# Expert blocks of a mixture-of-experts kernel: next rows turned two gate steps earlier, rounding moved ahead of the next Gelu

## The chip, the cores and the metric

One core of a Trainium2 chip runs the whole program. The metric is the time of one execution on the device in microseconds (us); less is better.

## The reference

A post-layernorm transformer layer on x [2, 2048, 256]: attention with 16 heads and relative positions, then a mixture of experts. Only the second half matters here:

```python
probs = softmax(x @ router_w.T)                    # 8 experts, the best 2 of each token are used
gates_e = token_probs of the chosen experts, 0 elsewhere
for each expert e:                                  # D = 256, F = 1024
    y = gelu(x @ wg[e].T + wg_b[e])
    h = y * (x @ w1[e].T + w1_b[e])
    out += (h @ w2[e].T + w2_b[e]) * gates_e[e]
x = layernorm(x + out)
```

## The kernel before

The stages run one after the other: projection, attention, norm and router logits, routing, experts, combination. Routing gives every token two slots in a buffer of rows that is sorted by expert and cut into blocks of 256 rows; each expert has its own whole number of blocks, known only at run time, so every engine runs a loop over the 8 experts (four pairs, an even and an odd one, `par` 0 and 1) and in it a loop over the blocks `lo` to `hi` of the expert. Each engine's instruction order is written out by hand; semaphores with running counts tie the engines.

Values that go through TensorE (PE) are split into two float16 halves, a high one (the rounded value) and a low one (what the rounding left), and each product is three matmuls (`HALVES`).

One block, engine by engine, with FT = 8 steps f:

- SyncE loads the rows of a block into `xin`, one block ahead, once the earlier rows are turned, and stores the result `yout`.
- PE: `gate_up(f)` makes the gate and the up product of 128 hidden features, 12 matmuls of 256 columns into `gu` (4 buffers). `down_product(f)` is 6 matmuls that add the features of step f to `ye_ps`. Order: gates 0, 1, 2, then down 0, gate 3, down 1, ..., gate 7, down 5; then `turn_x`, 4 transposes of the next block's rows into `xe_ps` (L1270), then downs 6 and 7. `gate_up(0)` of the next block waits for `x_low`, that both halves of its rows are written.
- ScalarE (ACT): for each step the Gelu (L1333), and behind the Gelu of step f the rounded value `hh` high of step f-1 (L1338). Last of all `turned_high` (L1318), the high half of the next rows.
- VectorE (DVE): for each step the product `hid` (L1387, "mul"), and behind the mul of step f the low half of `hh` of step f-1 (L1392, "sub"). Then `turned_low` (L1366), then `yout` (L1397), which waits for the last down.
- GpSimd (POOL): as soon as an expert's last down is done, it splits the weights of the expert after the next one to run: three casts (L1354) and three subtractions (L1358) of 128x2048. ScalarE issues the loads of weights at the start of each expert, and VectorE copies the expert's biases to `bcur` (L1379), for which the first Gelu waits.

Below, gate f, Gelu f, mul f, copy f (L1338), sub f (L1392) and down f stand for these instructions of step f.

Of the kernel before, what the change touches and what calls it, by code (L numbers as in the profile page):

```python
# [29 lines left out]
ALU = mybir.AluOpType  # L30
ACT = mybir.ActivationFunctionType
# [7 lines left out]
FT = F // P  # L39
# [1143 lines left out]
def stage_experts(nc, d, g, w, bounds):  # L1183
# [4 lines left out]
    with ExitStack() as ctx:  # L1188
        def sb(name, shape, dt):
            return ctx.enter_context(nc.sbuf_tensor(name, shape, dt))  # L1190

        def sem(name):
            return ctx.enter_context(nc.semaphore(name))
# [9 lines left out]
        hid = sb("hid", [P, 4, BLK], F32)  # L1203
        hh = sb("hh", [P, FT, 2, BLK], F16)
# [12 lines left out]
        hidden = sem("e_hidden")  # L1217
        h_high = sem("e_h_high")
        h_low = sem("e_h_low")
        down = sem("e_down")  # L1220
# [8 lines left out]
        def span(eng, e):  # L1229
            lo = eng.value_load(bounds[0:1, bass.ds(e, 1)], min_val=0, max_val=NBLK - 1)  # L1230
            hi = eng.value_load(bounds[0:1, bass.ds(e + E, 1)], min_val=1, max_val=NBLK)
            return lo, hi
# [29 lines left out]
        @block.tensor  # L1262
        def _(pe):
            def turn_x(blk):

                pe.wait_ge(x_in, blk * 16 + 16)
                pe.wait_ge(x_low, blk + 1)
                for i in range(2):
                    for ct in range(CT):
                        last = nc.tensor.transpose(x_ps[:, ct, i * P:(i + 1) * P], xin[:, i, ct * P:(ct + 1) * P], ident[:, :])  # L1270
                last.then_inc(x_turned, 1)

            def gate_up(blk, f, par):
                if f == 0:
                    pe.wait_ge(x_low, blk + 2)
                pe.wait_ge(hidden, blk * FT + f + 1)
                for n in range(2):
                    for ct in range(CT):
                        for k, (wp, xp) in enumerate(HALVES):
                            at = ct * F + f * P  # L1280
                            last = nc.tensor.matmul(gu[:, f % 4, n, :], wh[:, par, n, wp, at:at + P], xh[:, xp, ct, :],  # L1281
                                                    start=(ct == 0 and k == 0), stop=(ct == CT - 1 and k == 2),
                                                    skip_group_check=True)
                last.then_inc(gu_ready, 1)

            def down_product(blk, f, par):
                pe.wait_ge(h_low, blk * FT + f + 1)
                if f == 0:
                    pe.wait_ge(y_ready, blk + 1)
                for i in range(2):  # L1290
                    for k, (wp, hp) in enumerate(HALVES):
                        last = nc.tensor.matmul(y_ps[:, i, :], hh[:, f, hp, i * P:(i + 1) * P],  # L1292
                                                wh[:, par, 2, wp, f * C:(f + 1) * C],
                                                start=(f == 0 and i == 0 and k == 0), stop=(f == FT - 1 and k == 2),
                                                skip_group_check=True)
                last.then_inc(down, 1)

            pe.wait_ge(const_in, 64)
            turn_x(0)
            with pe.Fori(0, E // 2) as pair:  # L1300
                for par in range(2):
                    lo, hi = span(pe, pair * 2 + par)
                    pe.wait_ge(w_low, pair * 2 + (par + 1))
                    pe.sem_inc(passed, 1)
                    with pe.Fori(lo, hi) as blk:
                        for f in range(FT):
                            gate_up(blk, f, par)
                            if f >= 2:
                                down_product(blk, f - 2, par)
                        turn_x(blk + 1)  # L1310
                        down_product(blk, FT - 2, par)
                        down_product(blk, FT - 1, par)

        @block.scalar
        def _(act):
            def turned_high(blk):
                act.wait_ge(x_turned, blk + 1)
                nc.scalar.activation(xh[:, 0], x_ps[:, :, :], ACT.Copy).then_inc(x_high, 1)  # L1318

            turned_high(0)  # L1320
            with act.Fori(0, E // 2) as pair:
                for par in range(2):
                    e = pair * 2 + par
                    lo, hi = span(act, e)

                    act.wait_ge(w_low, e + 1)
                    load_weights(act, d, w, (e + 2) % E, par)
                    act.wait_ge(biases, e + 1)
                    with act.Fori(lo, hi) as blk:
                        for f in range(FT + 1):  # L1330
                            if f < FT:
                                act.wait_ge(gu_ready, blk * FT + f + 1)
                                nc.scalar.activation(act_out[:, f % 4, :], gu[:, f % 4, 0, :], ACT.Gelu,  # L1333
                                                     bias=bcur[:, par, 0, f:f + 1]).then_inc(gated, 1)
                            if f >= 1:
                                act.wait_ge(hidden, blk * FT + (f - 1) + 1 + 4)
                                act.wait_ge(down, blk * FT + (f - 1) + 1)
                                nc.scalar.activation(hh[:, f - 1, 0, :], hid[:, (f - 1) % 4, :], ACT.Copy).then_inc(h_high, 1)  # L1338
                        turned_high(blk + 1)
            for par in range(2):  # L1340
                act.wait_ge(w_in[par], 48 * (E // 2 + 1))

# [19 lines left out]
        @block.vector  # L1362
        def _(dve):
            def turned_low(blk):
                dve.wait_ge(x_high, blk + 1)
                nc.vector.tensor_tensor(xh[:, 1], x_ps[:, :, :], xh[:, 0], ALU.subtract).then_inc(x_low, 1)  # L1366

            dve.sem_inc(x_low, 1)
            dve.sem_inc(hidden, 4)
            dve.sem_inc(down, 8)  # L1370
            dve.sem_inc(y_ready, 1)
            dve.sem_inc(y_out, 16)
            dve.wait_ge(const_in, 64)
            turned_low(0)
            with dve.Fori(0, E // 2) as pair:
                for par in range(2):
                    e = pair * 2 + par
                    lo, hi = span(dve, e)
                    nc.vector.tensor_copy(bcur[:, par], ball[:, :, bass.ds(e, 1), :].rearrange("p k a f -> p k (a f)")  # L1379
                                          ).then_inc(biases, 1)  # L1380
                    dve.wait_ge(biases, e + 1)
                    dve.sem_inc(passed, 1)
                    with dve.Fori(lo, hi) as blk:
                        for f in range(FT + 1):
                            if f < FT:
                                dve.wait_ge(gated, blk * FT + f + 1)
                                nc.vector.scalar_tensor_tensor(  # L1387
                                    out=hid[:, f % 4, :], in0=gu[:, f % 4, 1, :], scalar=bcur[:, par, 1, f:f + 1],
                                    in1=act_out[:, f % 4, :], op0=ALU.add, op1=ALU.mult).then_inc(hidden, 1)
                            if f >= 1:  # L1390
                                dve.wait_ge(h_high, blk * FT + (f - 1) + 1)
                                nc.vector.tensor_tensor(hh[:, f - 1, 1, :], hid[:, (f - 1) % 4, :], hh[:, f - 1, 0, :],  # L1392
                                                        ALU.subtract).then_inc(h_low, 1)
                        turned_low(blk + 1)
                        dve.wait_ge(down, blk * FT + FT + 8)
                        dve.wait_ge(y_out, blk * 16 + 16)
                        nc.vector.tensor_tensor(yout[:, :, :], y_ps[:, :, :],  # L1397
                                                b2[:, bass.ds(e, 1), :].to_broadcast([P, 2, C]), ALU.add).then_inc(y_ready, 1)
# [161 lines left out]
```

## Time and profile before

| | |
|---|---|
| median of 3 runs | 2918.26 us (2914.14 to 2919.91) |
| profiled execution, span | 2925.4 us |
| PE / DVE / ACT / POOL busy in the span | 85% / 71% / 50% / 33% |
| expert blocks, in time | about 2115 to 2826 us |

The profiled execution is one of its own; its span is 7.1 us (0.24%) above the median of the timed runs, and no other time of it is given. Names in a row are the program's: `out<-in`. A duration of a group of matmuls written x12 runs from the first one's start to the last one's modelled end; one matmul is 0.27 us from start to end, and several overlap. An instruction of DVE or ACT can likewise begin a little before the one ahead of it has ended.

### The profile page before, as it was taken

The page shows a single profiled execution, that of the slowest core. Times are in us where ns is not written, and L with a number is a line of the kernel's source. Part 1 is how long each engine was busy: PE and PEld are TensorE (multiplying, and loading weights), DVE is VectorE, ACT ScalarE, POOL GpSimd, SP SyncE. Part 2 cuts the span into 40 slices and gives each one's busy share as a digit, 9 for nine tenths or more (in the row PEclk, how much of TensorE's full clock was granted, in tenths as well). Part 3 has the DMA queues.
Part 4 walks back from the last instruction along what each step waited for, and adds up shares of the span by engine and source line. Part 5 has one row for each costly group of instructions (what it writes and reads, how often), then busy time and mean ns, then how long its engine had stood idle before and what let it go on. Part 6 is the DMA issues. An engine that isn't in the chain of part 4 may idle for free. (4 is left out here: it accounts for less than half of the span.)

```text
span 2925.4 us, 58048 instructions
## 1 busy us (share of the span) xinstructions
PE 2472.7 (85%) x18000; PEld 1297.9 (44%) x18001; DVE 2088.7 (71%) x4374; ACT 1476.7 (50%) x1931; POOL 970.1 (33%) x988
## 2 busy tenths in 40 slices
PE   5739999999999999999999999981098888898860
PEld 2303433433334333343433434261077777787750
DVE  4549998998998989989989999353045555545546
ACT  3303666666666666666666666721043433434320
POOL 5513423424333242332423424333702222202226
PEclk9857999999999999999999999995599999999985
DMA  9995111111111111120110110023311221202214
GB/s 216 215 152 201 24 38 35 34 33 32 33 37 35 26 46 23 26 54 15 34 46 15 41 39 1 1 65 128 102 66 68 72 72 65 72 29 72 72 51 143
DMA packets 170448, 184.80 MB, mean 63 GB/s; under 512 B 26344, under 2 KB 152424, under 8 KB 170088
## 3 DMA queue, kind: packets, MB, share of 16 engines
q1 hardware_dynamic: 140408, 116.08, 16.7%
q10 hardware_dynamic: 20064, 35.92, 4.0%
q0 software_dynamic: 9744, 29.89, 3.0%
q8 instruction: 123, 2.02, 0.3%
q14 instruction: 109, 0.89, 0.1%
HBM read 120.87 MB, written 60.56 MB: 62 GB/s over the span
## 5 line engine op out<-in xcount | busy, mean ns | idle before, releaser
L762 DVE TENSOR_REDUCE part<-mx_ps 128x1 f32<-128x512 f32 (+1 forms) x2048 | 1240.3, 650 | 131.9 <-PE mx_ps L535 105.0
L706 ACT ACTIVATE prob<-sc_ps 128x1024 f32<-128x1024 f32 x1024 | 992.0, 1021 | 464.7 <-PE sc_ps L560 275.7
L535 PE MATMUL mx_ps<-kmax,qop 96*128 96x512 f16 (+3 forms) x2400 | 710.7, 349 | 52.5 <-DMA qop<-scratch_qs 48.4
L572 PE MATMUL acc<-prob,vals 128*32 128x512 f32 x4096 | 545.5, 605 | 6.0 <-POOL prob L832 6.0
L535 PEld LDWEIGHTS mx_ps<-kmax,qop 96*128 96x128 f16 x2400 | 210.1, 98 | 595.6 <-DVE part L762 330.8
L1281 PE MATMUL gu<-xh,half 128*128 128x256 f16 x3552 | 437.6, 278 | 12.6 <-issue 11.0
L804 POOL TENSOR_SCALAR_AFFINE_SELECT prob<-prob 128x256 f32<-128x256 f32 x256 | 104.5, 408 | 1008.0 <-ACT prob L706 1008.0
L1281 PEld LDWEIGHTS gu<-xh,half 128*128 128x128 f16 x3552 | 351.1, 100 | 66.4 <-issue 20.6
L560 PE MATMUL sc_ps<-qop,kexp 97*128 97x512 f16 (+3 forms) x1280 | 360.3, 347 | 3.9 <-ACT joint L706 0.8
L1387 DVE SCALAR_TENSOR_TENSOR hid<-gu,bcur,act_out 128x256 f32<-128x256 f32 x296 | 142.5, 483 | 297.6 <-ACT act_out L1333 297.6
L1333 ACT ACTIVATE act_out<-gu,bcur 128x256 f32<-128x256 f32 x296 | 140.0, 474 | 400.8 <-PE gu L1281 400.7
L557 PE MATMUL sc_ps<-qop,kexp 97*128 97x512 f16 (+3 forms) x1152 | 327.1, 347 | 4.9 <-ACT prob L706 4.5
L766 DVE CUSTOM_DVE_ANT_0 masked<-mx_ps,mask 128x384 f32<-128x384 f32 x512 | 281.0, 549 | 21.5 <-PE mx_ps L540 21.5
L1292 PE MATMUL ye_ps<-half,hh 128*128 128x256 f16 x1776 | 242.8, 277 | 60.2 <-DVE hh L1392 59.9
L1292 PEld LDWEIGHTS ye_ps<-half,hh 128*128 128x128 f16 x1776 | 168.2, 99 | 105.7 <-DVE hh L1392 50.2
L1354 POOL CAST half<-raw 128x2048 f16<-128x2048 f32 x24 | 44.5, 1895 | 505.4 <-PE ye_ps L1292 496.0
L706 ACT ACTIVATE joint<-sc_ps 128x1024 f32<-128x1024 f32 x128 | 124.8, 1022 | 165.9 <-PE sc_ps L565 165.0
L1392 DVE TENSOR_TENSOR hh<-hid,hh 128x256 f16<-128x256 f32 x296 | 195.5, 660 | 6.0 <-ACT hh L1338 3.6
L832 POOL TENSOR_TENSOR prob<-prob,joint 128x256 f32<-128x256 f32 x256 | 185.8, 726 | 21.4
L540 PE MATMUL mx_ps<-kmax,qop 96*128 96x128 f16 x1536 | 175.1, 224 | 2.0
L540 PEld LDWEIGHTS mx_ps<-kmax,qop 96*128 96x128 f16 x1536 | 112.4, 99 | 139.3 <-DVE part L762 116.7
L804 POOL TENSOR_SCALAR_AFFINE_SELECT joint<-joint 128x1024 f32<-128x1024 f32 x128 | 137.5, 1096 | 69.3 <-ACT joint L706 68.8
(136 smaller groups left out, 1957.4 us busy)
## 6 DMA issues: line engine op xcount, KB each, us to landing
qop<-scratch_qs SPq DMA_DIRECT2D x480, 64.0 KB, 2.3
raw<-in_w ACTq DMA_DIRECT2D x20, 1024.0 KB, 9.8
scratch_xs<-zero POOLq DMA_DIRECT2D x21, 512.0 KB, 12.4
raw<-in_wg ACTq DMA_DIRECT2D x10, 1024.0 KB, 5.1
xin<-scratch_xs SPq DMA_DIRECT2D x39, 256.0 KB, 2.7
scratch_ys<-yout SPq DMA_DIRECT2D x37, 256.0 KB, 2.2
scratch_qs<-stg SPq DMA_DIRECT2D x16, 512.0 KB, 7.1
scratch_vs<-vst SPq DMA_DIRECT2D x32, 256.0 KB, 8.2
```

Source lines behind the costliest of these rows:

```text
L535: last = nc.tensor.matmul(bank[:, col:col + width], q(cls), kmax[0:NSPLIT, h, run[0] * P:run[0] * P + width], start=True, stop=True, skip_ ...
L540: last = nc.tensor.matmul(bank[:, n * P:(n + 1) * P], q(cls), kmax[0:NSPLIT, h, T * P:(T + 1) * P], start=(n == 0), stop=(n == 2), skip_gr ...
L557: last = nc.tensor.matmul(out[:, 0:split], k(t), q(HIGH, 0, split), start=True, stop=True, skip_group_check=True)
L560: last = nc.tensor.matmul(out[:, split:CH], k(t), q(LOW, split, CH), start=True, stop=True, skip_group_check=True)
L572: last = nc.tensor.matmul(acc[32 * h:32 * h + 32, :], vals[:, key_block(c, step), h, :], prob[:, (2 * step + h // 2) % NP, h % 2, :], star ...
L706: nc.scalar.activation(into, sc_ps[:, pair, :, :], ACT.Exp, scale=SCALE).then_inc(exped, 1)
L762: nc.vector.reduce_max(into, mx_ps[:, pos % NM, 0:width], AX).then_inc(slot_free, 1)
L766: nc.vector.tensor_tensor_reduce(out=masked[:, :], in0=mx_ps[:, pos % NM, 0:3 * P], in1=mask[:, :], scale=1.0, scalar=2 * NEG, op0=ALU.add ...
L804: return nc.gpsimd.affine_select(out=tile, in_=tile, pattern=blocks + [[-sign, P]], compare_op=op, fill=0.0, base=0, channel_multiplier=sign)
L1281: last = nc.tensor.matmul(gu[:, f % 4, n, :], wh[:, par, n, wp, at:at + P], xh[:, xp, ct, :], start=(ct == 0 and k == 0), stop=(ct == CT - ...
L1292: last = nc.tensor.matmul(y_ps[:, i, :], hh[:, f, hp, i * P:(i + 1) * P], wh[:, par, 2, wp, f * C:(f + 1) * C], start=(f == 0 and i == 0 a ...
L1392: nc.vector.tensor_tensor(hh[:, f - 1, 1, :], hid[:, (f - 1) % 4, :], hh[:, f - 1, 0, :], ALU.subtract).then_inc(h_low, 1)
```

## The change

In the PE program the 4 transposes of the next block's rows move from behind gate 7 and down 5 to behind gate 5 and down 3. In the ACT and the DVE program the copy and the sub of step f-1 move from behind to ahead of the Gelu and the mul of step f, and the split of the next rows (`turned_high`, `turned_low`) moves from behind the last copy and sub to directly behind the last Gelu and mul, ahead of copy 7 and sub 7. No operation is added or removed.

```diff
@@ PE
                             gate_up(blk, f, par)
                             if f >= 2:
                                 down_product(blk, f - 2, par)
-                        turn_x(blk + 1)
+                            if f == FT - 3:
+                                turn_x(blk + 1)
                         down_product(blk, FT - 2, par)
                         down_product(blk, FT - 1, par)
@@ ACT
                         for f in range(FT + 1):
+                            if f >= 1:
+                                act.wait_ge(hidden, blk * FT + (f - 1) + 1 + 4)
+                                act.wait_ge(down, blk * FT + (f - 1) + 1)
+                                nc.scalar.activation(hh[:, f - 1, 0, :], hid[:, (f - 1) % 4, :], ACT.Copy).then_inc(h_high, 1)
                             if f < FT:
                                 act.wait_ge(gu_ready, blk * FT + f + 1)
                                 nc.scalar.activation(act_out[:, f % 4, :], gu[:, f % 4, 0, :], ACT.Gelu,
                                                      bias=bcur[:, par, 0, f:f + 1]).then_inc(gated, 1)
-                            if f >= 1:
-                                ... (the same copy)
-                        turned_high(blk + 1)
+                            if f == FT - 1:
+                                turned_high(blk + 1)
@@ DVE
                         for f in range(FT + 1):
+                            if f >= 1:
+                                dve.wait_ge(h_high, blk * FT + (f - 1) + 1)
+                                nc.vector.tensor_tensor(hh[:, f - 1, 1, :], hid[:, (f - 1) % 4, :], hh[:, f - 1, 0, :],
+                                                        ALU.subtract).then_inc(h_low, 1)
                             if f < FT:
                                 dve.wait_ge(gated, blk * FT + f + 1)
                                 nc.vector.scalar_tensor_tensor(
                                     out=hid[:, f % 4, :], in0=gu[:, f % 4, 1, :], scalar=bcur[:, par, 1, f:f + 1],
                                     in1=act_out[:, f % 4, :], op0=ALU.add, op1=ALU.mult).then_inc(hidden, 1)
-                            if f >= 1:
-                                ... (the same sub)
-                        turned_low(blk + 1)
+                            if f == FT - 1:
+                                turned_low(blk + 1)
                         dve.wait_ge(down, blk * FT + FT + 8)
```

## Rows read from the trace of the kernel before

**Rows 1.** The head of the page.
```profile
span 2925.4 us, 58048 instructions
```

**Rows 2.** The tile `xe_ps`: ACT's group (durations min/median/max in ns, first and last start).
```profile
L1318 ACT ACTIVATE xh<-xe_ps x38: 578/579/597, 2116.6 to 2824.1; 128x512 f16<-128x512 f32 x38
```

**Rows 3.** Windows of two blocks: busy times, then granted PE clock, DMA share, GB/s.
```profile
2392.01:2409.11 17.10, 16.59 (x150) 14.31 (x149) 8.00 (x18) 6.83 (x17) 0.00 (x0) 1.00 0.11 32
...
2350.60:2375.00 24.40, 19.98 (x149) 15.44 (x150) 18.26 (x18) 6.83 (x17) 16.96 (x6) 0.86 0.39 141
```

**Rows 4.** Timeline of PE, one block: start, us, operation, [idle before, releaser].
```profile
2392.01 4.10 PE L1281 MATMUL gu<-xh,half 128*128 128x256 f16 x36
...
2396.29 0.83 PE L1292 MATMUL ye_ps<-half,hh 128*128 128x256 f16 x6 [0.18 <-DVE hh L1392]
...
2406.12 0.82 PE L1292 MATMUL ye_ps<-half,hh 128*128 128x256 f16 x6
...
2406.78 0.60 PE L1270 MATMUL xe_ps<-idente,xin 128*128 128x128 f32 x4
...
2407.70 1.49 PE L1292 MATMUL ye_ps<-half,hh 128*128 128x256 f16 x12 [0.33 <-DVE hh L1392]
...
2409.11 4.10 PE L1281 MATMUL gu<-xh,half 128*128 128x256 f16 x36
```

**Rows 5.** Timeline of ACT and DVE at the start of that block.
```profile
2393.53 0.47 ACT L1333 ACTIVATE act_out<-gu,bcur 128x256 f32<-128x256 f32 x1 [2.38 <-PE gu L1281]
...
2394.84 0.47 ACT L1333 ACTIVATE act_out<-gu,bcur 128x256 f32<-128x256 f32 x1 [0.84 <-PE gu L1281]
2395.21 0.41 ACT L1338 ACTIVATE hh<-hid 128x256 f16<-128x256 f32 x1
...
2395.74 0.41 DVE L1392 TENSOR_TENSOR hh<-hid,hh 128x256 f16<-128x256 f32 x1
```

**Rows 6.** Timeline of ACT and DVE at the end of that block.
```profile
2406.32 0.47 ACT L1333 ACTIVATE act_out<-gu,bcur 128x256 f32<-128x256 f32 x1 [1.19 <-PE gu L1281]
...
2406.83 0.48 DVE L1387 SCALAR_TENSOR_TENSOR hid<-gu,bcur,act_out 128x256 f32<-128x256 f32 x1 [1.15 <-ACT act_out L1333]
...
2407.35 0.42 ACT L1338 ACTIVATE hh<-hid 128x256 f16<-128x256 f32 x1 [0.25 <-DVE hid L1387]
...
2407.67 0.58 ACT L1318 ACTIVATE xh<-xe_ps 128x512 f16<-128x512 f32 x1
...
2407.80 0.43 DVE L1392 TENSOR_TENSOR hh<-hid,hh 128x256 f16<-128x256 f32 x1 [0.15 <-ACT hh L1338]
...
2408.28 0.69 DVE L1366 TENSOR_TENSOR xh<-xe_ps,xh 128x512 f16<-128x512 f32 x1
```

**Rows 7.** Timeline where an odd expert begins, and its first block.
```profile
2347.72 1.48 PE L1292 MATMUL ye_ps<-half,hh 128*128 128x256 f16 x12 [0.33 <-DVE hh L1392]
...
2349.47 5.57 POOL L1354 CAST half<-raw 128x2048 f16<-128x2048 f32 x3 [60.87 <-PE ye_ps L1292]
...
2350.60 4.10 PE L1281 MATMUL gu<-xh,half 128*128 128x256 f16 x36 [1.39 <-issue]
2351.16 0.22 DVE L1379 COPY bcur<-ball 128x16 f32 x1 [1.02 <-issue]
...
2355.12 12.52 POOL L1358 TENSOR_TENSOR half<-raw,half 128x2048 f16<-128x2048 f32 x3
...
2355.65 3.87 DVE L1392 TENSOR_TENSOR hh<-hid,hh 128x256 f16<-128x256 f32 x1
...
2367.98 0.83 PE L1292 MATMUL ye_ps<-half,hh 128*128 128x256 f16 x6 [0.38 <-DVE hh L1392]
```

**Rows 8.** Timeline: an even expert begins (DVE), and ACT behind its first block.
```profile
2272.48 1.76 DVE L1379 COPY bcur<-ball 128x16 f32 x1 [1.31 <-issue]
...
2296.99 1.28 ACT L1333 ACT_TABLE_LOAD   x1
```

**Rows 9.** Timeline: two gate steps of first blocks.
```profile
2368.64 1.47 PE L1281 MATMUL gu<-xh,half 128*128 128x256 f16 x12
...
2559.49 2.62 PE L1281 MATMUL gu<-xh,half 128*128 128x256 f16 x12
```

**Rows 10.** The tile `half`'s POOL group, from the answer on line 1354.
```profile
L1354 POOL CAST half<-raw x24: 1890/1897/1898, 2109.1 to 2735.4; 128x2048 f16<-128x2048 f32 x24
```

More of the change, by code:

```diff
@@ L1334, in _ @@
                                                      bias=bcur[:, par, 0, f:f + 1]).then_inc(gated, 1)
-                            if f >= 1:
-                                act.wait_ge(hidden, blk * FT + (f - 1) + 1 + 4)
-                                act.wait_ge(down, blk * FT + (f - 1) + 1)
-                                nc.scalar.activation(hh[:, f - 1, 0, :], hid[:, (f - 1) % 4, :], ACT.Copy).then_inc(h_high, 1)
-                        turned_high(blk + 1)
+                            if f == FT - 1:
+                                turned_high(blk + 1)
             for par in range(2):
@@ L1389, in _ @@
                                     in1=act_out[:, f % 4, :], op0=ALU.add, op1=ALU.mult).then_inc(hidden, 1)
-                            if f >= 1:
-                                dve.wait_ge(h_high, blk * FT + (f - 1) + 1)
-                                nc.vector.tensor_tensor(hh[:, f - 1, 1, :], hid[:, (f - 1) % 4, :], hh[:, f - 1, 0, :],
-                                                        ALU.subtract).then_inc(h_low, 1)
-                        turned_low(blk + 1)
+                            if f == FT - 1:
+                                turned_low(blk + 1)
                         dve.wait_ge(down, blk * FT + FT + 8)
```

## The prediction

> **What bounds the kernel now.** The page first: only the expert blocks are touched by the change, and their splits of rows run from 2116.6 to 2824.1 us, 38 of them, one ahead of all blocks and one in each of 37 blocks [rows 1, 2]. The stages before and after stand as they are. The windows of single blocks come next, since the page's busy shares are means over unlike stages. Most blocks are copies of each other: 17.10 us long, PE busy 16.59 of them, at a granted clock of 1.00, the upper of its two levels, 2.4 GHz; the first block of each expert is longer, 24.40 us from its first gate to the next block's, at a mean of 0.86, with POOL at work beside it [rows 3]. POOL's group says 24 casts, three for each of 8 experts [rows 10], so 8 blocks are of the long kind and 29 of the short one. PE sets the pace of the short ones, and what matters is where it stands still.
>
> The timeline of PE shows two such places and their causes [rows 4]. I call the start of gate 0 (2392.01) zero of the block. Six matmuls of a down take 0.66 (2406.12 to 2406.78), so one is issued every 0.109 us, and 36 of them, gates 0 to 2, end at 3.93. Down 0 starts at 4.28: 0.35 late, released by sub 0. At the end, down 5 starts at 2406.12, which I call zero of the tail; the transposes follow at 0.66 and down 6 at 1.58, released by sub 6, though the transposes were issued by 1.10. The next gate 0 comes at 2.99. The reader is to see in these rows that the transposes now stand in time in which PE would wait anyhow.
>
> **Part 1: copy and sub ahead of the next Gelu and mul, start of a block.** Now copy 0 starts at 3.20, behind Gelu 1 (2.83), for which it waits though mul 0 was long done, and sub 0 at 3.73 [rows 5]. In the new order copy 0 hangs on mul 0 alone. Spacings from the tail's rows: Gelu to mul 0.51, mul start to copy 0.52, copy start to sub 0.45 [rows 6]. Gelu 0 at 1.52, mul 0 at 2.03, copy 0 at 2.55, sub 0 at 3.00, its end at 3.42, down 0 free to start 0.06 later, before 3.93. The wait of 0.35 goes. Gelu 1, due at 2.83, starts behind copy 0 at about 2.9, which nothing on PE feels: its gate buffer is needed again at gate 5. In the following steps PE needs 1.97 a step, and ACT's ring Gelu, mul, copy is 1.03 plus a copy of 0.41, so no new wait arises. Worth -0.35 in each of the 29 short blocks, -10.2 us. In the 8 long blocks sub 0 is not free to run: in them a sub beside a POOL subtraction takes 3.87 us instead of 0.41 and ends when that one of POOL's three (12.52 together) ends [rows 7]. One sub gets through per POOL instruction in either order, as sub f+1 asks for its turn at the earliest about 1.0 us (mul 0.40, copy, sub) after sub f has ended, well inside the next 4.2. So the downs there start when they start now: 0.
>
> **Part 2: the transposes.** Four of them take 0.60 with the last one's 0.27, so three spacings are 0.33, and the four cost 4 x 0.109 = 0.44 of PE's time [rows 4]. Behind down 3 PE does not wait in a short block; gate 6 simply starts later. In the long ones down 3 follows the last blocked sub (2367.98) and no wait follows it, so there too they are on the path [rows 7]. Their cover, the wait for sub 6, is gone or rather left empty: +0.44 x 37 = +16.3 us. Above, they cost 0.47 if the change between number types takes the 0.03 by which their weight load is longer than its spacing: +1.1 more. Below, they can't cost less than the issue, unless PE waits at gate 6 or down 4, which has its place among the rivals. SyncE's load of further rows, released by the transposes, comes some 2 us sooner, into a DMA share of 0.11 [rows 3], and its store waits for `yout` as now: 0.
>
> **Part 3: the tail.** Now, with down 5 at 0: Gelu 7 at 0.20, mul 7 at 0.71, copy 7 at 1.23, the high half of the rows at 1.55, sub 7 at 1.68, the low half at 2.16 to 2.85, gate 0 at 2.99 [rows 4, 6]. In the new order sub 6 is old, so down 6 follows down 5 at 0.66 and ends at 1.31. ACT: Gelu 7 at 0.20, the high half 0.37 behind it (the spacing of Gelu 1 and copy 0 in [rows 5]) at 0.57 to 1.15, copy 7 at 1.23 to 1.65. DVE: mul 7 at 0.71, the low half at 1.18 to 1.87, and sub 7, queued behind it, at 1.80 if the overlap is that of mul and the next operation (0.08), at 1.87 if there is none. It ends at 2.21 to 2.30, down 7 starts at 2.26 to 2.35 and takes 0.66. PE stands still for 1.0 us between downs 6 and 7. The next gate 0 no longer waits for the low half, only for its turn: 2.92 to 3.05; I take 2.96, near the lower end because the rows show the overlap everywhere. Against 2.99 that is -0.03 (from -0.07 to +0.06) at 29 inner ends of blocks, -0.9 us (-2.0 to +1.7). So what splitting the rows first gives, having the low half early, is given back as sub 7 waits for it: down 7 takes the place of gate 0 as the thing that is late.
>
> **Part 4: ends of experts.** At these 8 ends PE's next gate comes 1.6 us behind down 7 for `issue`, its loop's end and the reading of bounds [rows 7], so the low half never mattered. What counts is when the wait of down 7 is passed: now at sub 7's end, 2.11, then at 2.21. +0.1 x 8 = +0.8 us (0 to +1.6). POOL, `yout` and the biases hang on down 7 and shift with it. The table load of 1.28 in front of Gelu 0 in blocks of even experts stands in ACT's idle time [rows 8], and copy 7 ends before it can be missed: with 1.4 us to spare, 0.
>
> **The sum.** -10.2 + 16.3 - 0.9 + 0.8 = +6.0 us, of which a short block gets -0.35 + 0.44 - 0.03 = +0.06, 17.16 instead of 17.10. The profiled execution would have a span of 2925.4 + 6.0 = 2931.4, and the median 2918.3 + 6.0 = 2924.3 us. The bounds of these terms alone give +4 to +9. One cost is not in the rows as a rule: of the first blocks of odd experts, one has a gate step of 2.62 in the lower clock, where PE's pace counts, and others 1.47 at the same place [rows 9]. What falls at the lower level may shift with a new phase, by some 1.2 us a step, down by one or up by three such steps: -1.2 to +3.6.
>
> **Rivals.**
> *A, faster: the subs gain a turn on POOL.* In the first block of an odd expert POOL's third cast starts about 3.7 us behind its first (two thirds of 5.57), at 2353.2, gate 0 plus 2.6 [rows 7]. I have sub 0 ask at 3.0. Were it there by 2.6 it would slip in between two casts, every later sub would be one POOL instruction earlier, and down 3 would start up to 4.2 us sooner: 4 x -4.2 = -16.8, in sum -11, 2907 us. Against it stands a miss of 0.4 us in a chain whose links the rows give to 0.02. For it, that the new order asks 0.7 sooner than the old. The Trainium skill, page "SBUF — State Buffer", section "Who interferes with whom", has the two engines hold a shared pair of ports one at a time, whichever begins first keeping it for its whole instruction; by that rule too the order of arrival alone decides, and the trace agrees with the hold (3.87 us).
> *B, slower: the biases miss a gap.* At an odd expert the copy of biases starts 1.69 us behind POOL's first cast and takes 0.22; at an even one it takes 1.76, held for a whole further cast [rows 7, 8]. The odd one makes it by under 0.2 us. If the DVE program's end, now with sub 7 in front, brings it that much later, Gelu 0 of four experts starts about 1.3 us later: +5.2, in sum +11, 2929.5 us. Against it: both hang on down 7.
> *C, slower: the clock.* PE's pauses in a short block are gathered into one of 1.0 us. If that brought the lower level for one gate step after each, at the 1.2 us that such a step costs more [rows 9]: 37 x 1.2 = +44, 2968 us. Against it: the pause of 1.4 to 1.6 us at an expert's start is followed by 36 matmuls in 4.10, full speed [rows 7]. The Trainium skill, page "TensorE: Matmul & The Clock Gate", section "A second HAM failure mode: psum-queue depth-cycling", tells of small pauses between groups of matmuls that bring the clock down again and again; by that rule C would be the result, and the trace speaks against it.
> *D: the transposes are hidden all the same,* because PE waits at down 4 or gate 6 for something that I hold to be early: half of them or more, -8 to -16, in sum -2 to -10, about 2912 us. The steady steps show no idle time in front of these, so nothing speaks for it.
>
> **How the numbers follow.** The forecast has 0.76, A 0.06, B 0.08, C 0.03, D 0.07. 0.2% is 5.8 us, about what a measurement can tell from no change. My sum lies on that line, so the forecast's 0.76 goes 0.39 to slower and 0.37 to the same; with B and C slower has 0.50; D gives 0.03 to the same and 0.04 to faster, which with A has 0.10. The range: the terms' bounds with the clock's, +3 to +13, and on the lower side the small end of D and the scatter of the runs shown (3 us to either side): 2916 to 2931.5. It leaves out A, C and the far half of D.
>
> **What would show it.** In the profile of the changed kernel: down 0 directly behind gate 2, no idle time; transposes behind down 3; idle time of about 1.0 us in front of down 7, released by sub 7, and none in front of down 6; short blocks of 17.16 (17.12 to 17.25); sub 0 in first blocks still ending with POOL's instruction; 24 casts and one sub to each of POOL's. A short block under 17.05 would say that part 2 or 3 is wrong, one over 17.3 that the tail is longer or the clock is not at its upper level. First blocks shorter by 4 us would be A; a copy of biases of over 1 us at an odd expert, B.

## The result and the profile after

The changed kernel takes 2922.86 us (median of 20 runs, 2916.22 to 2934.30), the kernel before 2918.20 (median of 20, 2911.78 to 2921.56). The ratio is 1.0019, 95% interval 1.0010 to 1.0027: slower by 4.7 us, surely more than nothing and just inside the 0.2% that the prediction drew as its line. Forecast were 2924.3 us.

The profiled execution has a span of 2927.6 us against 2925.4 [rows 1]. This difference can't be read as the change's: gate 0 of the first block starts at 2109.9 us in it and at 2118.2 in the one before, though nothing ahead of the expert blocks was changed. Over all profiles shown here, two more of the kernel before among them, this start lies anywhere between 2101 and 2118. So the blocks themselves have to be compared. I measure them from the first weight load of gate 0 to that of the next block's gate 0; the sum of 36 such stretches is 690.3 us before and 700.3 after, and 690.2 and 691.7 in two further profiles of before, 696.9 in a second one of after.

The windows of one short and one long block after (the long one is the first block of an odd expert, and one of those that were about 2 us longer than their kind, see e10 to e12), with the columns of [rows 3]:

```profile
2387.87:2405.00 17.13, 16.33 (x150) 14.44 (x148) 8.44 (x18) 7.39 (x17) 0.00 (x0) 1.00 0.10 31
2187.14:2213.53 26.39, 21.23 (x149) 16.54 (x150) 16.36 (x18) 7.17 (x17) 16.88 (x6) 0.81 0.37 136
```

A short block has 17.13 us instead of 17.10, at full clock. PE in the end of one short block and in the next one (timeline, columns as in [rows 4]):

```profile
2384.93 1.47 PE L1292 MATMUL ye_ps<-half,hh 128*128 128x256 f16 x12
...
2387.20 0.83 PE L1292 MATMUL ye_ps<-half,hh 128*128 128x256 f16 x6 [0.80 <-DVE hh L1389]
...
2387.87 4.09 PE L1281 MATMUL gu<-xh,half 128*128 128x256 f16 x36
...
2391.80 0.82 PE L1292 MATMUL ye_ps<-half,hh 128*128 128x256 f16 x6
...
2398.35 0.60 PE L1270 MATMUL xe_ps<-idente,xin 128*128 128x128 f32 x4
...
2398.79 1.47 PE L1281 MATMUL gu<-xh,half 128*128 128x256 f16 x12
```

Down 0 starts 3.93 behind gate 0, with no idle time: in [rows 4] it was 4.28, 0.18 of it shown as a wait for sub 0. The transposes hold PE from 2398.35 to 2398.79, 0.44. Downs 5 and 6 run as one group from 2384.93, with no wait; down 7 waits for sub 7 and starts 2.27 behind down 5, and the next gate 0 follows at 2.94 (2.99 before).

ACT and DVE in that tail, beside [rows 6] (zero is down 5 at 2384.93):

```profile
2385.13 0.47 ACT L1338 ACTIVATE act_out<-gu,bcur 128x256 f32<-128x256 f32 x1 [0.52 <-PE gu L1281]
2385.50 0.59 ACT L1319 ACTIVATE xh<-xe_ps 128x512 f16<-128x512 f32 x1
2385.64 0.48 DVE L1393 SCALAR_TENSOR_TENSOR hid<-gu,bcur,act_out 128x256 f32<-128x256 f32 x1 [0.57 <-ACT act_out L1338]
2386.12 0.69 DVE L1368 TENSOR_TENSOR xh<-xe_ps,xh 128x512 f16<-128x512 f32 x1
2386.16 0.42 ACT L1335 ACTIVATE hh<-hid 128x256 f16<-128x256 f32 x1
2386.73 0.42 DVE L1389 TENSOR_TENSOR hh<-hid,hh 128x256 f16<-128x256 f32 x1
```

Read from the top: the high half of the rows follows Gelu 7 at 0.57, the low half starts at 1.19, and sub 7, whose copy was done at 1.65, stands behind it until 1.80. Those 0.12 us between 1.68 and 1.80 are what down 7 waits longer.

And at the start of a block, beside [rows 5]:

```profile
2389.38 0.47 ACT L1338 ACTIVATE act_out<-gu,bcur 128x256 f32<-128x256 f32 x1 [2.81 <-PE gu L1281]
...
2390.41 0.42 ACT L1335 ACTIVATE hh<-hid 128x256 f16<-128x256 f32 x1 [0.55 <-DVE hid L1393]
2390.73 0.46 ACT L1338 ACTIVATE act_out<-gu,bcur 128x256 f32<-128x256 f32 x1
2390.86 0.43 DVE L1389 TENSOR_TENSOR hh<-hid,hh 128x256 f16<-128x256 f32 x1 [0.48 <-ACT hh L1335]
```

Copy 0 is ahead of Gelu 1, and sub 0 starts 2.99 behind gate 0 (3.73 before).

The first block of an odd expert, beside [rows 7]:

```profile
2344.90 5.56 POOL L1356 CAST half<-raw 128x2048 f16<-128x2048 f32 x3 [61.44 <-PE ye_ps L1292]
...
2346.10 4.10 PE L1281 MATMUL gu<-xh,half 128*128 128x256 f16 x36 [1.46 <-issue]
2346.61 0.21 DVE L1381 COPY bcur<-ball 128x16 f32 x1 [1.03 <-issue]
...
2349.09 1.65 DVE L1389 TENSOR_TENSOR hh<-hid,hh 128x256 f16<-128x256 f32 x1 [0.48 <-ACT hh L1335]
...
2351.62 3.33 DVE L1389 TENSOR_TENSOR hh<-hid,hh 128x256 f16<-128x256 f32 x1 [0.48 <-ACT hh L1335]
...
2363.42 0.83 PE L1292 MATMUL ye_ps<-half,hh 128*128 128x256 f16 x6 [2.06 <-DVE hh L1389]
```

Sub 0 asks 0.7 us sooner than before and gains nothing: it takes 1.65 and ends 0.28 behind the third cast, as the later subs end 0.28 behind POOL's subtractions. Those ask about 0.9 us behind the end of the one before and take 3.33 instead of 3.87, until the same end. Down 3 starts 17.32 behind gate 0; it was 17.38. The biases still make their gap (0.21).

Where the blocks' time went, each kind taken from the trace:

| stretch, gate 0 to gate 0 | before | after | times |
|---|---|---|---|
| short block inside an expert | 17.10 | 17.13 | 21 |
| last block of an expert, with the passage to the next | 18.57 to 18.99 | 18.81 to 19.29 | 7 |
| first block, even expert | 25.8 | 26.0 | 3 |
| first block, odd expert | 24.3 | 24.5 to 24.6 | 4 |
| first block, even or odd, when longer | 26.0 to 26.2 | 26.2 to 26.45; 28.0 | see below |

The column "times" counts places among the 36 stretches, leaving out the very first block; the last row is of blocks at the same places that came out longer. A long block is 24.3 us, not the 24.40 of the prediction: its window in [rows 3] ends 0.09 behind the next block's first matmul.

21 x 0.03 + 7 x 0.27 + 7 x 0.22 = +4.1 us: nearly the +4.7 of the timed runs. The rest of the profile's +10 is in three first blocks that were about 2 us longer still, and 0.5 in the very first one.

This table counts from first weight load to first weight load. In the changed kernel gate 0 of a block inside an expert has its first weights loaded about 0.1 us ahead of its first matmul, and gate 0 of an expert's first block does not. So this way of measuring takes 0.1 from a first block and gives it to a last one. From first matmul to first matmul the change costs 0.03 in a short block, 0.18 to 0.21 in a last one and 0.30 to 0.33 in a first one of ordinary length.

### The profile page after: what moved, and what is told of

Its sections match the earlier page's. It is cut to its first block and busy times, and to the rows that moved or that the text cites. A ratio compares the mean times of both kernels' runs of the same rounds, so it can differ in the third digit from the quotient of the medians.

```text
span 2927.6 us, 58048 instructions
## 1 busy us (share of the span) xinstructions
PE 2468.3 (84%) x18000; PEld 1303.1 (45%) x18001; DVE 2098.5 (72%) x4374; ACT 1495.8 (51%) x1931; POOL 969.1 (33%) x988
## 5 line engine op out<-in xcount | busy, mean ns | idle before, releaser
L1335 ACT ACTIVATE hh<-hid 128x256 f16<-128x256 f32 x296 | 123.4, 417 | 209.0 <-DVE hid L1393 206.6
```

## The experiments

All times below are ratios to the kernel before on the same chip. "Short" is the short block of the profile.

| kernel | median us | ratio (95%) | short us |
|---|---|---|---|
| e1 rounding ahead only | 2905.23 | 0.9955 (0.9943 to 0.9967) | 16.75 |
| e2 transposes and split only | 2943.33 | 1.0089 (1.0076 to 1.0102) | 17.79 |
| e3 transposes only | 2933.65 | 1.0056 (1.0041 to 1.0071) | 17.53 |
| e4 rounding and transposes | 2927.61 | 1.0035 (1.0022 to 1.0048) | 17.18 |
| e5 change, sub 7 first | 2922.53 | 1.0012 (1.0003 to 1.0021) | 17.03 |
| e6 transposes behind gate 7 | 2903.70 | 0.9945 (0.9931 to 0.9959) | 16.60 |
| e7 before, POOL in pieces | 2872.62 | 0.9847 (0.9834 to 0.9861) | 17.10 |
| e8 e6 and POOL in pieces | 2842.11 | 0.9741 (0.9727 to 0.9754) | 16.60 |
| e9 change, POOL in pieces | 2874.35 | 0.9849 (0.9830 to 0.9869) | 17.13 |

**e1: the rounding alone.** ACT and DVE loops as in the change, but the other two parts undone:

```diff
-                            if f == FT - 3:
-                                turn_x(blk + 1)
+                        turn_x(blk + 1)
-                            if f == FT - 1:
-                                turned_high(blk + 1)
+                        turned_high(blk + 1)
                             (turned_low likewise)
```

> Copy and sub ahead of the next Gelu and mul as in the change; transposes behind down 5 and split of rows behind sub 7 as before. Theory of the chain: the wait of 0.35 us before down 0 goes, the tail still ends at 2.99 us behind down 5 (the low half of the rows ends at 2.85 as before), the transposes stand in a wait again: short blocks 16.75 us, 29 of them, in sum -10 us against the kernel before, about 2908 us, ratio 0.9965. Rival (the rounding itself delays Gelus, or the clock falls in the first blocks): short blocks 17.0 or more, and no change or slower.

Measured: 0.9955, 13 us faster, short blocks of 16.75 as worked out, last blocks 0.36 shorter (18.25 for 18.61 behind an even expert). The ordinary first blocks gain less than 0.1 (24.2 and 25.7). The timeline of PE in a short block:

```profile
2376.76 4.10 PE L1281 MATMUL gu<-xh,half 128*128 128x256 f16 x36
...
2391.18 0.60 PE L1270 MATMUL xe_ps<-idente,xin 128*128 128x128 f32 x4
...
2392.68 0.83 PE L1292 MATMUL ye_ps<-half,hh 128*128 128x256 f16 x6 [0.25 <-DVE hh L1387]
```

The transposes stand ahead of down 6, and down 7 is 2.15 behind down 5 (2390.53), held by sub 7. This one part of the change gains 0.35 us a block, and the other two take it back.

**e2: the other two parts without it.** Copy and sub stand behind the next Gelu and mul as before; `turn_x` at `f == FT - 3`, `turned_high` and `turned_low` at `f == FT - 1` as in the change.

> Transposes behind down 3 and split directly behind the last step's operations as in the change, but copy and sub behind the next Gelu and mul as before. Theory of the chain: wait before down 0 of 0.35 stays, transposes cost 0.44, and the tail has ACT in the order Gelu 7, copy 6, high half, copy 7 and DVE mul 7, sub 6, low half, sub 7: low half 1.5 to 2.2 us behind down 5, sub 7 ends at 2.55, down 7 at 2.6, next gate 3.3: short blocks 17.8 to 17.9, in sum about +25 us, 2943 us, ratio 1.0085. Rival (an early split helps by itself, since the next gate no longer waits for the low half): short blocks 17.5 or less, at most +12 us.

Measured: 1.0089, short blocks 17.79. The early split does not help by itself: in the old order the rows' halves stand in front of copy 7 and sub 7, which come later already, and the tail grows by 0.25 beside the transposes' 0.44.

**e3: only the transposes moved.**

```diff
-                        turn_x(blk + 1)
+                            if f == FT - 3:
+                                turn_x(blk + 1)
```

> Only the four transposes moved, behind down 3; all else as before. Theory: they fill a wait where they are now, so moving them costs all of their 0.44 us per block: short blocks 17.54, 37 x 0.44 = +16 us, about 2934.5 us, ratio 1.0056. Rival (transposes hidden at the new place too, or the tail shortens as PE reaches down 6 sooner): short blocks 17.10 to 17.2 and ratio within 1.002.

Measured: 1.0056, short blocks 17.53. In the timeline of PE the wait ahead of down 6 has grown from 0.33 to 0.76:

```profile
2398.97 0.60 PE L1270 MATMUL xe_ps<-idente,xin 128*128 128x128 f32 x4
2399.41 1.47 PE L1281 MATMUL gu<-xh,half 128*128 128x256 f16 x12
...
2404.27 1.48 PE L1292 MATMUL ye_ps<-half,hh 128*128 128x256 f16 x12 [0.76 <-DVE hh L1393]
```

This is the dearest part of the change, priced alone: 0.43 a block, all of it paid. The rival that the transposes are hidden at either place falls.

**e4: the change without the early split.** `turned_high` and `turned_low` behind copy 7 and sub 7 as before, the rest as in the change.

> The change without its third part: copy and sub ahead, transposes behind down 3, but the split of the rows behind copy 7 and sub 7 as before. Theory: -0.35 + 0.44 and a tail of 2.99, so short blocks 17.19, which is 0.06 more than the change has (17.13); in sum +6.5 us for the parts against the kernel before, about 2924.5 us, ratio 1.002. Rival (splitting early is what makes the change lose or what saves it): more than 0.3 us a block away from the change to either side, 10 us or more.

Measured: 1.0035, short blocks 17.18. Against the change's 17.13 the early split is worth 0.05, near the 0.06 that was expected. The whole is 3 us dearer than expected: 1.002 lies just below the interval, which starts at 1.0022.

**e5: sub 7 ahead of the low half.**

```diff
-                            if f == FT - 1:
-                                turned_low(blk + 1)
+                        turned_low(blk + 1)
```

> The change with one thing turned round: on DVE sub 7 stands ahead of the low half of the next rows again (ACT keeps the high half ahead of copy 7). Theory: sub 7 starts behind copy 7 at 1.68 us of the tail instead of 1.80, down 7 starts at 2.15 instead of 2.27, the low half is done at 2.7 and is missed by nobody: short blocks 17.02, 0.11 less than the change, over 37 blocks -4 us, about 2919 us, ratio 1.000. Rival (order on DVE means nothing, as down 7 is held by ACT or by PE's queue): 17.13 and 1.0015 to 1.002.

Measured: short blocks 17.03, 0.10 less than the change, so the queue place on DVE is what held down 7. The timeline of DVE and PE shows it (zero is 2400.39, down 5):

```profile
2402.07 0.43 DVE L1389 TENSOR_TENSOR hh<-hid,hh 128x256 f16<-128x256 f32 x1 [0.48 <-ACT hh L1335]
2402.41 0.68 DVE L1368 TENSOR_TENSOR xh<-xe_ps,xh 128x512 f16<-128x512 f32 x1
2402.55 0.83 PE L1292 MATMUL ye_ps<-half,hh 128*128 128x256 f16 x6 [0.69 <-DVE hh L1389]
2403.23 1.04 PE L1281 MATMUL gu<-xh,half 128*128 128x256 f16 x8
```

Sub 7 starts at 1.68, down 7 at 2.16, and gate 0 at 2.84. The timed runs can't tell it from the change (1.0012 against 1.0019), and the expected 1.000 lies just outside the interval: the mechanism is shown by the trace alone, and its gain of 4 us is not found in the time. Its profile has all three even experts' first blocks at 27.7 to 27.9 us, of which more below; whether the gain went there is not shown.

**e6: the transposes where PE has time.** Directly behind gate 7, ahead of down 5, with ACT as in the change and DVE as in e5:

```diff
                             gate_up(blk, f, par)
+                            if f == FT - 1:
+                                turn_x(blk + 1)
                             if f >= 2:
                                 down_product(blk, f - 2, par)
-                        turn_x(blk + 1)
```

> Copy and sub ahead of the next Gelu and mul; transposes directly behind gate 7, ahead of down 5; ACT: Gelu 7, high half, copy 7; DVE: mul 7, sub 7, low half. Theory: the transposes are done early enough for the high half to stand in ACT's idle time behind Gelu 7 and still lie in PE's wait; counted from the end of gate 7, down 7 runs 2.15 to 2.81 and the low half is ready at 2.7 to 2.8, so gate 0 comes at 2.85 to 2.9 instead of 2.99: short blocks 16.60 to 16.65, in sum about -15 us against the kernel before, 2903 us, ratio 0.995. Rival (the transposes cost their 0.44 here as behind down 3): short blocks 17.05, about -1 us.

Measured: 0.9945, 13.8 us faster than before and 19 faster than the change; short blocks 16.60.

```profile
2392.53 0.60 PE L1270 MATMUL xe_ps<-idente,xin 128*128 128x128 f32 x4
...
2392.96 1.47 PE L1292 MATMUL ye_ps<-half,hh 128*128 128x256 f16 x12
2393.16 0.60 ACT L1319 ACTIVATE xh<-xe_ps 128x512 f16<-128x512 f32 x1
...
2394.68 0.83 PE L1292 MATMUL ye_ps<-half,hh 128*128 128x256 f16 x6 [0.25 <-DVE hh L1389]
2395.36 0.83 PE L1281 MATMUL gu<-xh,half 128*128 128x256 f16 x6
```

From the end of gate 7 (2392.53) down 7 is at 2.15 and gate 0 at 2.83 (2395.36). PE's wait in the tail is filled with the transposes again, and the high half still stands in ACT's idle time. The timed runs can't tell e6 from e1 (0.9945, 0.9955); in the trace its short blocks are 0.15 shorter.

**e7: POOL's subtractions in four pieces each, on the kernel before.**

```diff
                     for n in range(3):
-                        last = nc.gpsimd.tensor_tensor(wh[:, 1 - par, n, 1, :], raw[:, 1 - par, n, :],
-                                                       wh[:, 1 - par, n, 0, :], ALU.subtract)
+                        for c in range(0, CT * F, 512):
+                            last = nc.gpsimd.tensor_tensor(wh[:, 1 - par, n, 1, c:c + 512], raw[:, 1 - par, n, c:c + 512],
+                                                           wh[:, 1 - par, n, 0, c:c + 512], ALU.subtract)
```

> The kernel before; only POOL's three subtractions of 128x2048 per expert are cut into four pieces of 512 columns each. Theory (a sub waits for the POOL instruction that runs, not for POOL's work): each wait falls from up to 3.9 us to about 1 us, PE keeps its pace of 1.97 us a step but for the biases' and casts' waits: first blocks of odd experts 24.3 to about 18, of even ones 25.8 to about 20, in sum some -45 us, about 2872 us, ratio 0.984. With it the lower clock in first blocks goes too. Rival (DVE gets the ports only when POOL's whole series is over, or the pieces cost POOL so much that nothing is won): first blocks of 24 us or more as before, ratio 0.998 or more.

Measured: 0.9847, 45 us faster; first blocks 19.0 (odd) and 19.9 (even). A sub now takes 0.97 where it took 3.87 [rows 7], beside POOL pieces of 1.22 us each (mean of eight); the other subs in such a block take 0.42 to 1.40. The mul beside them takes what it always does:

```profile
2324.01 9.75 POOL L1359 TENSOR_TENSOR half<-raw,half 128x512 f16<-128x512 f32 x8
2324.14 0.49 DVE L1388 SCALAR_TENSOR_TENSOR hid<-gu,bcur,act_out 128x256 f32<-128x256 f32 x1
...
2324.54 0.97 DVE L1393 TENSOR_TENSOR hh<-hid,hh 128x256 f16<-128x256 f32 x1
```

So the first blocks were long because a sub waits for the POOL instruction that is running, not for POOL's work as such. The granted clock, too, no longer falls in the seven first blocks behind the very first. That is not where most of the gain comes from: before, an odd expert's first block took 24.28 without a stretch at the lower level and 24.31 with one. The holds are also why the change's earlier asking brought nothing there.

**e8: e6 with POOL's casts and subtractions in pieces of 512 columns.**

> The kernel with transposes directly behind gate 7 (see its run), and POOL's casts and subtractions both cut into pieces of 512 columns. Theory: both gains add: -15 us, and first blocks without POOL's long holds, in which the wait of 0.35 before down 0 is gone as well: odd ones 17, even ones 19; in sum -65 us, about 2855 us, ratio 0.978. Rival (the gains overlap, as POOL's series then reaches further into the block and costs a wait at each sub): not under 2870 us.

Measured: 0.9741, 2842.11 us, 75 us less than the kernel before and 13 under the 2855 that I expected. The gain is more than the 14 us of e6 and the 45 of e7 together. The first blocks are down to 16.84 (odd) and 17.5 (even), from 19.0 and 19.9 in e7. What of this is due to cutting the casts, which e7 left whole, and what to e6's order, was not run apart. The window of an odd one, PE busy 16.33 of 16.80 at full clock, POOL at work all through:

```profile
2315.10:2331.90 16.80, 16.33 (x149) 14.23 (x150) 10.34 (x18) 7.46 (x17) 16.72 (x19) 1.00 0.59 213
```

This is the fastest version of all.

**e9: the change with e7's pieces.** The edit is that of e7, on the changed kernel.

> The changed kernel with POOL's three subtractions cut into four pieces each, to set beside the kernel before with the same cut (2872.6 us, first blocks of 19.0 and 19.9, hardly a matmul at the lower clock). Theory: with the clock out of the way the change costs what its chains say: short blocks 17.13 against 17.10, ends of experts +0.25, first blocks +0.1 to +0.3: +3 to +5 us, 2875 to 2878 us. Rival (the change's loss comes from more gate steps at the lower clock in first blocks): within 1.5 us of 2872.6.

Measured: 2874.35 us, 0.9849 against e7's 0.9847. This is between the two expectations, and the intervals (0.9830 to 0.9869) hold both. In the profiles, from the second block's gate on, the change costs 1.7 us: +0.03 in short blocks, +0.28 in last ones, -0.1 in first ones. Beside e7 its loss is too small to time.

**e10, e11, e12: before twice and after once more, profiled only.**

> The kernel before, profiled again. Theory (which gate steps of a first block fall at the lower clock is chance): the first blocks of experts, 24.3 or 25.8 in the first profile, show one to three of eight that are longer by about 1.9 us. Rival (the two kernels differ in it by their order): at most one such block, as in the first profile.

> The kernel before, profiled a third time; as the run ahead of it: theory one to three of eight first blocks longer by about 1.9 us, rival at most one.

> The changed kernel, profiled again. Short blocks 17.13 by either theory. Theory (chance): another set of first blocks is longer than in the first profile, where three of eight were longer by 1.9 to 2.2 us. Rival (the order brings it): the same ones, three or more.

Each profile has seven first blocks behind the very first. Those longer than their kind by 1.6 to 2.0 us were one, two and three in the three profiles of before (a second, e10, a third, e11), and four and two in the two of after (e12 the second). So e10 and e11 came out as the theory has it; the two in e12 are both among the first profile's four, which is neither "another set" nor "three or more". Two profiles of one kernel differ in it, so the order of instructions does not fix which blocks are longer. That chance alone does it is not shown, and the other runs speak against that: with the transposes where they were (before three times, e1) 7 of 28 were longer, all of odd experts; with the transposes earlier (after twice, e2 to e6) 29 of 49, ten of them of even experts. In e7, e8 and e9, with POOL in pieces, none was. Why stays open.

The clock shows one more difference. Gates 0 to 2 of an expert's first block, 4.10 us at the upper level, took 5.4 to 7.0 in some experts:

```profile
2187.14 5.77 PE L1281 MATMUL gu<-xh,half 128*128 128x256 f16 x36 [1.49 <-issue]
```

Leaving the very first expert out, this came in 14 of 42 experts in the profiles of the change, e12, e2, e4, e5 and e9, and in none of 56 in those of before (three), e1, e3, e6, e7 and e8. The six have in common a wait of 0.7 to 0.8 us in the tail (0.80 ahead of down 7 in the rows above; in e2 0.76 ahead of down 6 and 0.17 ahead of down 7), then six matmuls, and then the 1.4 to 1.9 us at the expert's start. In before, e1, e6, e7 and e8 the wait in the tail is 0.33 at most. e3 has the same 0.76 with twelve matmuls behind it, and none in its seven. At even experts the longer blocks go with it: in the change, e12, e2, e4 and e5, seven of the nine even first blocks that began this way were longer, at 27.7 to 28.3, and none of the other six was. It is not the only way to a longer block, as e3 (27.9, twice) and e6 (27.2) have such blocks without it. In e9 it made no visible difference (18.87 beside 18.86 to 18.91), and at odd experts a longer block that began so was about as long as one that did not (26.3 beside 26.2 in the change).

## Why the prediction came out as it did

**Start of a block, -0.35: right.** Down 0 at 3.93 and sub 0 at 2.99 as put; e1 gives the term alone. That first blocks get next to nothing from it (less than 0.1 in e1, put at 0) was right too, for the reason given: one sub per POOL instruction, which e7 confirms by making the instructions shorter.

**Transposes, +0.44: right.** 2398.35 to 2398.79, and e3 pays 0.43 a block.

**Tail, -0.03: right in mechanism, -0.05 in size.** Down 7 at 2.27 (2.26), next gate at 2.94 (2.96); e5 shows that sub 7's place in the queue is the whole of the 0.1 that could be had. With it a short block got +0.03 where +0.06 was put. The upper bound of 3.05 for the next gate is 0.04 more than its own terms, 2.35 + 0.66, and with it the terms' upper ends add up to +10.5, not +9; the measured +4.7 is below both.

**Passages between experts, +0.1: right.** A last block was to get +0.09 from the first two terms and +0.1 from the later sub 7, about +0.19. It grew by 0.18 to 0.21 from matmul to matmul. (The 0.23 to 0.31 from weight load to weight load hold 0.1 of the way of measuring.)

**First blocks, +0.41: too high.** They were given the transposes' 0.44 and the tail's -0.03. The ordinary ones grew by 0.30 to 0.33 from matmul to matmul (an odd one from 24.31 to 24.64). 0.06 of the difference is that everything that POOL holds comes 0.06 earlier relative to gate 0, down 3 at 17.32 instead of 17.38, for which the prediction put 0; the rest is the tail's 0.02.

Both misses go the same way: 0.03 in 21 short blocks and about 0.09 in 8 first ones are some 1.3 us, and +6.0 less 1.3 is the +4.7 that was timed (2.9 to 7.8 by the interval). That it meets to the tenth is luck: the sum is the small difference of two terms of 10 and 16 us, and the longer first blocks, which the sum has only in its range (-1.2 to +3.6 us for the clock), took more than that in the first profile, about 5 us.

**The rivals.** A (a sub slips in between the casts) fell: it asked at 2.99, as worked out, and the cast had begun. B fell: the biases' copy takes 0.21. D fell by e3. C, the clock, fell as I had put it: short blocks run at 1.00 after every pause. My reason against it, that the pause at an expert's start is followed by full speed, does not hold when a wait of 0.7 to 0.8 us comes just ahead of that pause, as the 5.77 row shows. The rule of the Trainium skill, page "TensorE: Matmul & The Clock Gate", section "A second HAM failure mode: psum-queue depth-cycling", that small pauses between groups of matmuls can bring the clock down, thus fits what is seen at this place in a third of the cases, and not what is seen inside an expert, where the granted clock stays at 1.00.

## What to carry to other kernels

Before an operation is moved "out of the way", look whether it stands in a wait: the transposes filled one, and moved to a full stretch of the same engine they cost their whole 0.44 us per block. When a chain of small steps over two engines feeds the next group of matmuls, let the step that finishes old values go ahead of the one that starts new ones (0.35 us a block here, for a change of order alone), and put last in the queue whatever nobody waits for yet. And the larger sum stood elsewhere: each long subtraction on POOL held up one of VectorE's subs, whose two inputs lie in SBUF (0.41 us became up to 3.9), while the muls beside it, with one input in PSUM, kept their 0.48. Cutting the subtractions in four gave 45 us.

## What the runs showed of the hardware that I had not expected

- POOL's subtractions of 128x2048 take 4.17 us each (three in 12.52), and four pieces of 512 columns 4 x 1.22 = 4.88: some 0.18 us more per piece, for subs of VectorE that fall from up to 3.9 us to 0.4 to 1.4.
- Not only operations with two SBUF inputs were held: the copy of the biases, with one, took 1.76 us beside a cast [rows 8], and 0.22 where it started just before a cast ended [rows 7].
- A wait of PE of 0.7 to 0.8 us and one of 1.4 to 1.9 with six matmuls between them were followed by the lower clock level in 14 of 42 cases; the second behind a wait of at most 0.33, or behind twelve matmuls, in none of 56.
- ACT's high half of the rows took 589 ns right behind a Gelu and 579 behind a copy (medians of 38 each; 599 behind a Gelu in e6).
